# Full attention: weight preparation moved into the layer norm, first operands split by VectorE, value projection placed behind

### What does this kernel compute?

```python
x = x + _L1_attn_ref(_layernorm(x), W_Q, W_K, W_V, W_K_prime, W_O, alpha)

def _L1_attn_ref(x, ...):
    q, k, v, kp = (_heads(x @ W.T) for W in (W_Q, W_K, W_V, W_K_prime))   # 16 heads of 8
    out_std = softmax(q @ k.T / sqrt(8)) @ v
    out_p = softmax(q @ kp.T / sqrt(8)) @ v
    out = alpha * out_std + (1.0 - alpha) * out_p
    return out @ W_O.T
```

### What does the change do?

The block's tensors `coefs`, `other`, `wqkk`, `wv`, `wo`, `lowest` and `V` are allocated ahead of the layer norm `ln4` by a new function, and stay until the attention ends. The three loads, the scaling of `wqkk`, the folding of alpha and the clears of `lowest` and `V` now stand in the layer norm's block, on SyncE and GpSimd; in the kernel before, VectorE did the scaling, the folding and the clears of `V`, and GpSimd the clear of `lowest`. In the attention block, TensorE and ScalarE no longer wait for any of it. For group 0 alone VectorE does the whole split, GpSimd starts with group 1. The projection of the values goes from two slots ahead of the queries to two slots behind the last keys, for all four sequences.

```diff
-def layernorm_block(nc, M, src, dst, name, shifted=None):
+def layernorm_block(nc, M, src, dst, name, shifted=None, full=None):
...
+        if full is not None:
+            SUM_ROW = 4
+
+            @block.sync
+            def _(sp):
+                sp.dma_start(M.f_wqkk[:, :, :], full["wqkk"].rearrange("p (y n) -> p y n", y=3)).then_inc(M.f_loaded, 16)
+                sp.dma_start(M.f_wv[:, :], full["wv_full"]).then_inc(M.f_loaded, 16)
+                sp.dma_start(M.f_wo[:, :], full["wo_full"]).then_inc(M.f_loaded, 16)
+
+            @block.gpsimd
+            def _(pool):
+                pool.wait_ge(M.full_loaded, 16 * M.full_dmas)
+                pool.tensor_scalar(M.f_other[:, :], M.sel[:, SUM_ROW:SUM_ROW + 1], -1.0, 1.0, ALU.mult, ALU.add).then_inc(M.f_folded, 1)
+                pool.tensor_scalar(M.f_coefs[:, 1:2], M.alpha[:, :], -1.0, 1.0, ALU.mult, ALU.add).then_inc(M.f_folded, 1)
+                pool.tensor_copy(M.f_coefs[:, 0:1], M.alpha[:, :]).then_inc(M.f_folded, 1)
+                pool.memset(M.f_lowest[:, :, :, :], 0.0).then_inc(M.f_prepared, 1)
+                pool.memset(M.f_V[:, :, :, :, AD + 1:32], 0.0).then_inc(M.f_prepared, 1)
+                pool.memset(M.f_V[:, :, :, :, AD:AD + 1], 1.0).then_inc(M.f_prepared, 1)
...
+                pool.wait_ge(M.f_loaded, 48)
+                for y, cols, factor in ((0, slice(0, 2 * AD), AD ** -0.5), (0, slice(2 * AD, 3 * AD), -AD ** -0.5),
+                                        (slice(1, 3), slice(AD, 2 * AD), -1.0)):
...
+                    pool.tensor_scalar(w, w, factor, None, ALU.mult).then_inc(M.f_prepared, 1)
+                pool.wait_ge(M.f_prepared, 7)
...
+def full_tensors(nc, ctx, M):
+
+    sb = lambda n, s: ctx.enter_context(nc.sbuf_tensor(f"full_{n}", s, F32))
+    sem = lambda n: ctx.enter_context(nc.semaphore(f"early_{n}"))
+    M.f_coefs, M.f_other = sb("coefs", [P, 2]), sb("other", [P, 1])
+    M.f_wqkk = sb("wqkk", [P, 3, 4 * P])
+    M.f_wv, M.f_wo = sb("wv", [P, D]), sb("wo", [P, 4 * D])
+    M.f_lowest = sb("lowest", [P, 2, TILES, P])
+    M.f_V = sb("V", [P, 2, TILES, AH, 32])
+    M.f_loaded, M.f_prepared, M.f_folded = (sem(n) for n in ("loaded", "prepared", "folded"))
...
-    FIRST, LAST = PROJECT - 2, SLOTS * GROUPS + OUT - SLOTS + 1
+    FIRST, LAST = PROJECT, SLOTS * GROUPS + OUT - SLOTS + 1
...
-            pe.wait_ge(M.full_loaded, 16 * M.full_dmas)
-            pe.wait_ge(prepared, 6)
-            pe.wait_ge(v_loaded, 16)
-            pe.wait_ge(out_loaded, 16)
...
-                u = begins(K, PROJECT - 2)
+                u = begins(K, PROJECT + 6)
                 if u is not None and u % 4 == 0:
                     s = u // 4
                     bank = take_bank(b_nth["v", s])
...
         @block.gpsimd
         def _(pool):
-            pool.memset(lowest[:, :, :, :], 0.0).then_inc(prepared, 1)
             for K in range(FIRST, LAST + 1):
                 for y in range(3):
                     u = begins(K, PROJECT + 2 * y)
-                    if u is not None:
+                    if u:
...
         @block.vector
         def _(dve):
-            dve.wait_ge(M.full_loaded, 16 * M.full_dmas)
-            dve.memset(V[:, :, :, :, AD + 1:32], 0.0)
...
                         dve.tensor_scalar(high[:, m % 2, :].bitcast(I32), plain[:, m % 2, :].bitcast(I32), LOW_BITS, None,
                                           ALU.bitwise_and).then_inc(cut, 1)
+                        if u == 0:
+                            sign = SIGNS + (y > 0)
+                            dve.tensor_scalar(rest[:, m % 2, :], plain[:, m % 2, :], M.sel[:, sign:sign + 1], None,
+                                              ALU.mult).then_inc(parted, 1)
+                            dve.wait_ge(cut, m + 1)
+                            dve.wait_ge(parted, m + 1)
+                            dve.tensor_tensor(qkk[:, u % KEPT, y, :], high[:, m % 2, :], rest[:, m % 2, :],
+                                              ALU.add).then_inc(split_ready, 1)
...
-            layernorm_block(nc, M, M.x, M.xh, "ln4")
-            full_attention_block(nc, M, A)
+            with ExitStack() as wide:
+                full_tensors(nc, wide, M)
+                layernorm_block(nc, M, M.x, M.xh, "ln4", full=A)
+                full_attention_block(nc, M)
```

More of the change, by code:

```diff
@@ L126, in _ @@
                 pool.memset(shifted[:, :, T:T + 2], 0.0).then_inc(opened, 1)
+        if full is not None:
[14 more added lines that the diff above has]
+                pool.memset(M.f_V[:, :, :, :, AD:AD + 1], 1.0).then_inc(M.f_prepared, 1)
+                pool.wait_ge(M.f_folded, 3)
+                pool.tensor_tensor(M.f_coefs[:, :], M.f_coefs[:, :], M.f_other[:, :].broadcast_to([P, 2]), ALU.mult).then_inc(M.f_folded, 1)
+                pool.wait_ge(M.f_folded, 4)
+                pool.tensor_tensor(M.f_coefs[:, :], M.f_coefs[:, :], M.sel[:, SUM_ROW:SUM_ROW + 1].broadcast_to([P, 2]),
+                                   ALU.add).then_inc(M.f_prepared, 1)
+                pool.wait_ge(M.f_loaded, 48)
+                for y, cols, factor in ((0, slice(0, 2 * AD), AD ** -0.5), (0, slice(2 * AD, 3 * AD), -AD ** -0.5),
+                                        (slice(1, 3), slice(AD, 2 * AD), -1.0)):
+                    w = M.f_wqkk[:, y, :].rearrange("p y (h e) -> p y h e" if y else "p (h e) -> p h e", e=32)
+                    w = w[:, :, :, cols] if y else w[:, :, cols]
+                    pool.tensor_scalar(w, w, factor, None, ALU.mult).then_inc(M.f_prepared, 1)
+                pool.wait_ge(M.f_prepared, 7)
         @block.scalar
@@ L1302, in _, with full_attention_block @@
                                      op0=ALU.mult, op1=ALU.add).then_inc(x_added, 1)
-def full_attention_block(nc, M, W):
+def full_tensors(nc, ctx, M):
[7 more added lines that the diff above has]
+    M.f_loaded, M.f_prepared, M.f_folded = (sem(n) for n in ("loaded", "prepared", "folded"))
+def full_attention_block(nc, M):
     GROUPS = 4 * SEQS
@@ L1310, in full_attention_block @@
     PROJECT = -14
-    FIRST, LAST = PROJECT - 2, SLOTS * GROUPS + OUT - SLOTS + 1
+    FIRST, LAST = PROJECT, SLOTS * GROUPS + OUT - SLOTS + 1
     SETS, KEPT = 4, 4
-    HI, SELECTED, SIGNS, SUM_ROW = 3 * AD, 0, 2, 4
+    HI, SELECTED, SIGNS = 3 * AD, 0, 2
     with ExitStack() as ctx:
@@ L1317, in full_attention_block @@
         a_full, a_free, b_full, b_free = (sem(n) for n in ("a_full", "a_free", "b_full", "b_free"))
[L1318 to L1326, removed]
+        values_done, values_out, mixed_ready = (sem(n) for n in ("values_done", "values_out", "mixed_ready"))
+        parted, split_ready, low_cut, low_ready, widened, cut = (
+            sem(n) for n in ("parted", "split_ready", "low_cut", "low_ready", "widened", "cut"))
+        coefs, wqkk, wv_full, wo_full, lowest, V = M.f_coefs, M.f_wqkk, M.f_wv, M.f_wo, M.f_lowest, M.f_V
         plain = sb("plain", [P, 2, T])
@@ L1332, in full_attention_block @@
         least = sb("least", [P, 2, TILES, 4, 2])
-        lowest = sb("lowest", [P, 2, TILES, P])
         recip = sb("recip", [P, 2, TILES, 4])
         wide = sb("wide", [P, 2, TILES, P])
-        V = sb("V", [P, 2, TILES, AH, 32])
         probT = sb("probT", [P, SETS, 4, T])
@@ L1378, in values_count @@
             return u * 8 + y * 4 + kb + 1
[L1380 to L1387, removed]
         @block.tensor
@@ L1487, in _ @@
         def _(act):
-            act.wait_ge(M.full_loaded, 16 * M.full_dmas)
-            act.wait_ge(prepared, 6)
             for K in range(FIRST, LAST + 1):
```

### Where does the old version spend its time?

One profiled execution on the slowest core, in us unless ns is written; L12 is line 12 of the kernel. 1 busy time (PEld: TensorE's weight loads), 2 busy tenths in 40 slices (PEclk: granted clock), 3 DMA queues, 4 the chain that ended last, 5 costly groups with the idle time before them and its releaser, 6 DMA issues. The chain is left out here.

```text
span 4371.3 us, 151568 instructions
## 1 busy us (share of the span) xinstructions
PE 4046.5 (93%) x66856; PEld 2974.8 (68%) x66856; DVE 3383.3 (77%) x4037; ACT 2584.3 (59%) x3022; POOL 2912.9 (67%) x3425
## 2 busy tenths in 40 slices
PE   8989969999999999999868887799999999999997
PEld 5655557777877777877633333677777877777775
DVE  5636568888888888888568884788888888887884
ACT  4424436666666666666437774466666666666664
POOL 2202168887888888888534440788878888888883
PEclk9999989999999999999969997899999999999998
DMA  4304233333233232232100000323332233333221
GB/s 149 123 10 152 94 92 81 86 83 82 70 81 87 81 81 81 73 89 76 32 11 1 1 1 2 107 77 86 81 81 81 73 91 82 81 83 82 74 67 36
DMA packets 164542, 316.94 MB, mean 73 GB/s; under 512 B 38760, under 2 KB 42480, under 8 KB 156848
## 3 DMA queue, kind: packets, MB, share of 16 engines
q1 hardware_dynamic: 153520, 241.18, 20.5%
q0 software_dynamic: 10368, 66.06, 4.7%
HBM read 92.03 MB, written 20.05 MB: 26 GB/s over the span
## 5 line engine op out<-in xcount | busy, mean ns | idle before, releaser
L678 PE MATMUL psum<-loc_w_hl,loc_z_lo 128*128 128x512 f32 x1152 | 514.9, 447 | 33.1 <-DMA loc_w_hl<-parted 26.2
L1079 POOL TENSOR_TENSOR loc_prob<-loc_prob,loc_recip 128x1024 f32<-128x1024 f32 x192 | 365.6, 1904 | 183.0 <-DVE loc_recip L1201 181.6
L924 ACT ACTIVATE loc_sq<-psum 128x1024 f32<-128x1024 f32 x192 | 196.6, 1024 | 468.5 <-PE psum L680 463.5
L1061 POOL TENSOR_TENSOR loc_rc_k<-loc_rc_k,loc_rs_k 128x1024 f32<-128x1024 f32 x192 | 454.0, 2365 | 22.2 <-DVE loc_rs_k L1178 22.2
L1164 DVE TENSOR_REDUCE loc_ssq<-loc_sq 128x16 f32<-128x1024 f32 x384 | 463.8, 1208 | 3.7 <-POOL loc_rn L1057 3.6
L679 PE MATMUL psum<-loc_w_hl,loc_z_hi 128*128 128x512 f32 x1152 | 460.9, 400 | 2.2 <-issue 2.2
L680 PE MATMUL psum<-loc_w_hl,loc_z_hi 128*128 128x512 f32 x1152 | 460.5, 400 | 0.7 <-issue 0.7
L1061 POOL TENSOR_TENSOR loc_rc_q<-loc_rc_q,loc_rs_q 128x1024 f32<-128x1024 f32 x192 | 459.5, 2393 | 0.0
L775 PE MATMUL psum<-loc_PT,loc_V 64*64 64x32 f32 x24576 | 408.8, 221 | 17.5 <-issue 16.8
L775 PEld LDWEIGHTS psum<-loc_PT,loc_V 64*64 64x64 f32 x24576 | 384.9, 136 | 43.4 <-issue 19.9
L795 PEld LDWEIGHTS psum<-loc_outT,loc_wo 128*128 128x128 f32 x3072 | 378.1, 194 | 19.1 <-issue 2.5
(11 more groups left out here) (198 smaller groups left out, 9716.6 us busy)
## 6 DMA issues: line engine op xcount, KB each, us to landing
loc_V<-loc_V SPq DMA_DIRECT2D x1152, 128.0 KB
loc_V<-loc_V SPq DMA_DIRECT2D x672, 64.0 KB
loc_w_hl<-parted POOLq DMA_DIRECT2D x36, 1024.0 KB, 8.2
parted<-moe_halves POOLq DMA_DIRECT2D x18, 1024.0 KB, 5.2
moe_spread<-moe_gates SPq DMA_DIRECT2D x64, 256.0 KB, 4.1
moe_raw<-in_wqkv POOLq DMA_DIRECT2D x18, 512.0 KB, 5.9
moe_w<-in_moe_w SPq DMA_DIRECT2D x32, 256.0 KB, 3.2
loc_wo<-in_wo SPq DMA_DIRECT2D x12, 512.0 KB, 4.1
```

Of the source, the lines that this page charges most:

```text
L678: pe.matmul(M.bank[bank + g], z_lo[:, r, tokens], w_hl[:, k, 0, cols], start=True, stop=False)
L1061: pool.tensor_tensor(rc, rc, rs[:, :], ALU.add).then_inc(added, 1)
L1079: pool.tensor_tensor(both, both, spread_heads(recip[:, :], 2 * WINDOW), ALU.mult).then_inc(p_ready, 1)
```

### How fast was the old version?

| | |
|---|---|
| median of 3 runs | 4389.28 us (4378.42 to 4394.66) |
| profiled execution, own time | 4373.36 us |
| profiled execution, span | 4371.3 us |
| TensorE matmul busy | 4046.5 us (93%) |
| VectorE busy | 3383.3 us (77%) |
| ScalarE busy | 2584.3 us (59%) |
| GpSimd busy | 2912.9 us (67%) |
| mean granted TensorE clock | 0.965 |

### What was predicted before the run?

The prediction took nothing as saturated, the stage filling: first scores move from 2230.6 to 2219.8 us, 10.8 us saved, all on the path. 4389.3 less 10.8 is 4378.5; it predicted 4378 us, range 4367 to 4389.

### Did it help?

The edit hardly moved the run time (-0.43%).

The kernel after takes 4367.32 us in the median of 20 runs (4350.99 to 4382.29), against 4388.32 us in the median of 20 runs of the kernel before (4371.7 to 4419.94). The ratio is 0.9957, with a 95% interval of 0.9943 to 0.9971: a saving of 0.43%, between 13 and 25 us.

A forecast was written before the change was run, and what follows sets the result against it.

The forecast's parts named there:

- the waits for weights: Ahead of the first projections: TensorE's wait for weights and scaling until 2216.89 us goes, projecting right behind the barrier; 5.0 us.
- the value projection: Start of attention: values no longer projected ahead of the queries, where they took 2.04 us; 1.8 us in the sum.
- the split: Ahead of the first scores: VectorE replaces slow GpSimd, 0.45 mask, about 0.45 product, 0.69 sum, 1.75 with gaps; 4.0 us.
- The way to a slower kernel: Layer norm: GpSimd's clears and scalings hold up VectorE some 13 us, moved projections add 3; about 4394; slower by over 0.5% 0.03.
- The three later projections: Value projections of the later sequences: moved eight slots, expected to cost nothing visible; 1 us each in the slower case.
- I expect the warm-up to shift, not to shrink: Clock at attention's start: at 0.50 even in the busy stretch behind the first scores, so no gain counted from it.
- a shrinking warm-up: Behind the first scores: VectorE's idle 1.2 us in 15, over some 30 us, would give only 2 to 4 us more.

### Why was the prediction right in its range and half short in its size?

The main cause of the measured gain is the earlier start of the attention. From the layer norm's first product to the first scores the kernel took 38.9 us before and 25.6 after, 13.2 us less, all of it on the path. Some 1.5 us more come from group 0, which ran in 26.6 us at a granted clock of 0.63 where it had taken 28.0 at 0.50. Together that is 14.7 us out of a median gain of 21 (13 to 25 by the interval).

The forecast was 4378 us, 10.8 less than before, and within half a per cent, where the ratio of 0.9957 lies. The range of 4367 to 4389 held the 4367.3 measured by 0.3 us only, and the gain was twice the forecast, so that the range held it is in part luck. The sum had three parts: 5.0 us for the waits for weights, 1.8 for the value projection, 4.0 for the split. Taken back one at a time from the changed kernel they were worth 7.6, 0.8 and 4.5 us. Point by point:

**The weights off the path, right in kind, 2.6 us short.** It was said that TensorE would begin to project right behind the barrier, GpSimd having time for the rest inside the layer norm. It began 0.75 us behind the last normalised product instead of 6.67, 0.9 us sooner than the 1.7 assumed. Moving the loads, the clears and the scaling alone brought the first scores from 38.9 to 31.2 us; putting them back into the kernel after took them from 25.6 to 33.2, 7.6 us either way. The way to a slower kernel, GpSimd holding VectorE up meanwhile, did not happen: from TensorE's first product of the layer norm to VectorE's last it took 18.4 us before (2191.77 to 2210.22) and after (2209.05 to 2227.43).

**The split by VectorE, right.** About 1.75 us were assumed for an operand, and 1.53 measured. With GpSimd doing it again in the otherwise changed kernel the first scores came 4.5 us later. The Trainium skill, in "GPSIMD Engine Reference", section 3.1, has a two-operand add on GpSimd at 1.96 times VectorE's time (2048 elements); the traces have 1.26 against 0.69 us at 512 elements, 1.8 times, and the product with a scalar at 1.79 against 0.48 us, 3.7 times.

**The values behind the queries, right and small.** The sum had 1.8 us for them, at the clock of before. With only the first sequence's values put ahead again the first scores came 1.2 us later, with all four sequences' 0.8, the projection itself taking 1.05 us at full clock where it had taken 2.04. The three later projections cost nothing that shows at either place: 400.33 and 400.34 us for groups 1 to 15, at the same clock.

**The clock, wrong.** "I expect the warm-up to shift, not to shrink" is the step that failed. It leaned on a stretch inside group 0 at a granted clock of 0.50, and the stretch that answers to it in the kernel after is still at 0.50; the gain lies ahead of it. The sum took the projections at the spacing of before, 1.7 us apart and 1.95 to the first copy, which is that of the half clock, and so had the projections set the pace. Behind the shorter pause (1.48 us idle instead of 7.39) the clock was still 1.00: 2.81 us for all six passes, 1.14 to the first copy, and VectorE's splits, 1.53 us each, set the pace. The start beat the sum by 2.4 us (13.2 against 10.8). Of these 0.9 are the sooner beginning behind the barrier, and 1.4 go with the clock: from the first projection to the first scores it took 6.50 us, where the sum had 7.9 (2211.9 to 2219.8; its steps as listed give 2219.65) and the changed kernel with the loads put back, which began to project at half clock, took 7.90. Group 0 gained 1.5 us more. Together that is 2.9, inside the 2 to 4 us at which the prediction priced a shrinking warm-up before it set it aside.

That the clock goes with the moved loads is shown: the four kernels besides the changed one that had them moved ran group 0 in 26.5 to 26.8 us at 0.57 to 0.63, and the two that had not, leaving out the kernel with idle products, in 27.8 and 28.0 at 0.52 and 0.50. One of those two had VectorE's split. Each is one trace, and how the clock makes the 1.5 us is less plain: two kernels ran group 0 in 26.46 us at 0.57 and 0.58, no slower than 26.58 at 0.63. Part of it is a shift after all. In the kernel after the clock was at 1.00 from 2242 to 2248 us, inside group 0; in the kernel before it rose to 0.94 from 2222 to 2225, ahead of the first scores, and stood at 0.50 all through group 0.

**What the pair of traces shows on top cannot be credited to the change.** The changed stage was 24.7 us shorter in its trace than before, 10.1 of it in groups 1 to 15 and the tail. The tail took 39.9 to 49.7 us over eight kernels, at clocks of 0.88 to 0.64, and took 49.67 us at 0.64 in a kernel that differed from the changed one only by the place of one value projection, some 430 us earlier. Groups 1 to 15 took 396.2 to 400.3 us, again by the clock of their first 20 us, and kernels with and without each part of the change stand at both ends. The Trainium skill, in "TensorE: Matmul & The Clock Gate", Part 1, under "What's actually happening", says that the gate's activity window is free-running and does not reset at a kernel's start, so that one kernel warms up at different points from run to run. The two tails with the same instructions and 7.7 us between them fit that; no run here shows the phase itself.

**Open.** The median gain of 21 us is 6 above the 14.7 that the traces tie to the change, inside the interval. Whether the change shifts the odds of a good clock in the tail or in the other layers was not settled. Nor was the median with all values projected first, a ratio of 0.9987 (0.9969 to 1.0006), so between 14 us less and 3 us more than the kernel before, where its start and group 0 gave 14.1 us less in its trace. Its ten runs had a mean granted clock of 0.966 on average, against 0.967 in the runs of the kernel before beside them and 0.970 in the kernel after with GpSimd's split; whether that low clock was chance or came of the change is not known.

### What carries over to other kernels?

Loads, clears and weight scaling that a stage does ahead of its first matmul belong into the stage before it, on an engine that idles there, and the slow elementwise engine should not stand in a chain that everything waits for, even if it is the right place once the pipeline is full. When a pause of TensorE shrinks, price the matmuls behind it at the full clock as well as at the half: here that was 1.4 of the 13.2 us at the start, and it changed which engine set the pace. And before a shorter stretch of unchanged code is credited to a change, look at its granted clock, and at the same stretch in a variant with the same code.

### What did the runs show of the hardware that was not expected?

- TensorE's clock can stay at half while the profile counts it busy without a gap. With fp32 products of 256 columns filled between the score products it was busy 12.00 of 12.00 us at a granted clock of 0.50, and in all of group 0, 37.3 us, at 0.52. The Trainium skill, in "TensorE: Matmul & The Clock Gate", Part 1, under "What's actually happening", names the two states idle, at 1.2 GHz, and busy, at 2.4 GHz; this stretch, busy by the profile's count, stood at the lower one.
- The spread between executions follows the clock. Among the 20 runs of the kernel after, the eight with a mean granted clock of 0.969 or less took 4374.3 us on average, the seven with 0.971 or more 4361.0.
- Clearing 128x2944 strided elements took 2.55 us on GpSimd and 2.51 on VectorE, with no loss to either: for a clear the two were equal, where the product with a scalar differed by 3.7 times.
